# Layer 1 of a four-layer gated model: attention loop rebuilt, with the expert routing inside it

### What does this kernel compute?

```python
for layer in range(4):
    x = x + tanh(g_xattn[layer]) * attention[layer](layernorm(x), ctx)
    x = x + tanh(g_ffn[layer]) * ffn[layer](layernorm(x))

# attention of layer 1: 16 heads of 128, 64 keys
q = rmsnorm((h @ Wq).reshape(B, 64, 16, 128)) * gq
k = rmsnorm((ctx @ Wk).reshape(B, 64, 16, 128)) * gk
v = (ctx @ Wv).reshape(B, 64, 16, 128)
y = softmax(q @ k.T / 128 ** 0.5) @ v          # per head
return y.reshape(B, 64, 2048) @ Wo

# experts of layers 0 to 2: route each token to its best two of 8
logits = h @ Wr
top_logits, top_idx = top_k(logits, 2)
weights = softmax(top_logits)
out = sum over the two: weights * (silu(h @ Wg[e]) * (h @ Wu[e])) @ Wd[e]
```

### What was edited?

- `normed_attention` (layer 1) is written anew. Products go round three banks (`ring`), and all transposes use one. The squares and their sums are made by ScalarE in one instruction per head with an accumulated output, and so are the exponentials, which read the scores and the negated maximum directly; VectorE no longer sums squares, subtracts the maximum or sums the exponentials.
- Each engine runs its own fixed list of tasks, each with a fixed lag in tiles, over 16 + 7 steps.
- `routing` does layer 1's routing tile by tile inside that loop; the stage behind the loop stays for layers 0 and 2 (`route_part`).
- The values of layers 1 and 3 take 64 context rows and 64 rows of probabilities per product, with even and odd heads in different halves of the array and different banks.
- There are two scratch buffers; the second is cleared by ten DMAs in layer 0's attention loop. Expert blocks are stored from GpSimd's queue, loaded from SyncE's. Layer 2's attention weights are loaded by ScalarE's queue as layer 1's experts start.

```diff
-        def moe_part(layer, key, hid, nw):
+        def route_part(layer, key, nw):
...
+        def expert_part(layer, key, hid):
...
                     def load_rows(j):
                         if j >= RING:
                             sp.wait_ge(sem(x_turned), at(x_turned, j - RING, 1))
...
+                    for j in range(NB):
+                        load_rows(j)
+
+                @block.gpsimd
+                def _(pool):
                     def store_rows(j):
...
+                        pool.wait_ge(sem(kept), at(kept, j, 1))
+                        pool.dma_start(scratch_blocks[layer % 2][r], rows_out[:, j % RING, :]).then_inc(rows_stored[j % RING], 16)
...
+        def routing(layer, key, nw, xn_r, xT_r):
...
+            def pe_turn(pe, i, bank):
+                pe.wait_ge(sem(applied), at(applied, i, 1))
+                for k in range(KC):
+                    mm = pe.transpose(bank[:, k * P:(k + 1) * P], xn_r[:, i % XR, k * P:(k + 1) * P], ident[:, :])
+                return mm
...
+            def pe_logits(pe, i, bank):
...
+                for k in range(KC):
+                    mm = pe.matmul(bank[:, 0:EXPERTS], xT_r[:, i % 2, k, :], wr[:, k, :], start=(k == 0), stop=(k == KC - 1))
+                return mm.then_inc(sem(logits), 1)
...
+            def pe_rank(pe, i, bank):
+                pe.wait_ge(sem(chosen), at(chosen, i, 1))
+                pe.matmul(bank[:, 0:EXPERTS], earlier[:, :], small(i, 64, EXPERTS), start=True, stop=False)
+                return pe.matmul(bank[:, 0:EXPERTS], ones[:, :], carried[:, i, :], start=False, stop=True).then_inc(sem(ranked), 1)
...
+            def pool_scatter(pool, i, n):
+                pool.wait_ge(sem(slotted), at(slotted, i, 1))
...
+                pool.indirect_dma_start(scratch[layer % 2], bass.IndirectOffsetOnAxis(slots_i[:, n, i:i + 1].bitcast(U32), 0),
+                                        xn_r[:, i % XR, :], None).then_inc(scattered[i % XR], 16)
...
+                if key == "l0x" and 2 <= i < 12:
+                    sp.dma_start(pieces(scratch[1])[:, i - 2, :], ffn_w[:, 8192:8192 + ZEROS]).then_inc(other_cleared, 16)
...
+            steps = TILES + 7
...
+            ring = [bank_p[0], bank_p[1], bank_t[1]]
...
+                    def values(i, g):
...
+                        for b in range(2):
+                            for a in range(2):
+                                half = slice(a * SEQ, (a + 1) * SEQ)
+                                mm = pe.matmul(values_bank(g, a)[:, b * 256:(b + 1) * 256], c_rows[i % 2][half, b, :],
+                                               PT[half, g, :, b * SEQ:(b + 1) * SEQ], start=True, stop=True)
...
+                    for n in range(steps):
+                        on(turn_probs, n - 5, 1)
+                        on(turn, n - 4, 1)
+                        on(project, n - 4, 4)
+                        on(turn, n - 4, 2)
+                        on(project, n - 4, 5)
+                        on(values, n - 5, 1)
...
+                        on(sum_heads, n - 4, 0)
+                        on(turn, n - 3, 0)
+                        on(project, n - 3, 3)
...
                     def square(i, j):
...
-                        act.activation(stage[:, j % 2, :], bank_p[j % 2][:, :], ACT.Square).then_inc(sem(sq), 1)
...
+                        for h in range(4):
+                            ins = act.activation(stage[:, j % 2, h * P:(h + 1) * P], bank[:, h * P:(h + 1) * P], ACT.Square,
+                                                 accum_out=ssq[:, 4 * j + h:4 * j + h + 1])
...
-                        act.activation(E[:, g, :, :], E[:, g, :, :], ACT.Exp, scale=score_scale).then_inc(sem(ex), 1)
+                        act.wait_ge(sem(smx), at(smx, i, g + 1))
+                        for h in range(8):
+                            ins = act.activation(E[:, g, h, :], bank_s[g][:, h * SEQ:(h + 1) * SEQ], ACT.Exp,
+                                                 bias=smax[:, g, 0, h:h + 1], accum_out=ssum[:, g, 0, h:h + 1])
...
         def masked_attention(layer, key, m, w2, score_scale):
...
                         for a, c in enumerate((c_even, c_odd)):
-                            mm = pe.matmul(banks_o[n][:, a * 256:(a + 1) * 256], c[:, b, :],
-                                           PT[:, g, :, b * SEQ:(b + 1) * SEQ], start=True, stop=True)
+                            half = slice(a * SEQ, (a + 1) * SEQ)
+                            mm = pe.matmul(banks_o[2 * g + a][:, b * 256:(b + 1) * 256], c[half, b, :],
+                                           PT[half, g, :, b * SEQ:(b + 1) * SEQ], start=True, stop=True)
```

More of the change, by code:

```diff
@@ L32 @@
 DRAWN = 4
+XR = 4
 LISTING = 14
@@ L114, in flamingo_kernel, with pieces @@
         block_no = sb("block_no", [1, NB])
-        scratch = nc.dram_tensor("expert_rows", (SCRATCH_BLOCKS * P, DIM), F32, kind="Internal").ap()
-        scratch_blocks = scratch.rearrange("(r p) d -> r p d", p=P)
+        scratch = [nc.dram_tensor(f"expert_rows_{n}", (SCRATCH_BLOCKS * P, DIM), F32, kind="Internal").ap() for n in range(2)]
+        scratch_blocks = [one.rearrange("(r p) d -> r p d", p=P) for one in scratch]
+        def pieces(one):
+            return one.rearrange("(p r) d -> p (r d)", p=P).rearrange("p (a b) -> p a b", b=ZEROS)
         small = {
@@ L630, in moe_part @@
+        def expert_part(layer, key, hid):
+            chunks = -(-hid // P)
+            wgu = [view(ffn_w, k * EXPERTS * 2 * hid, EXPERTS, 2 * hid) for k in range(KC)]
+            wd = [view(ffn_w, KC * EXPERTS * 2 * hid + c * EXPERTS * DIM, EXPERTS, DIM) for c in range(chunks)]
+            rows_of = [min(P, hid - c * P) for c in range(chunks)]
             S = counted
@@ L640, in _ @@
                 def _(sp):
-                    sp.wait_ge(scattered, 16 * 2 * TILES * (layer + 1))
+                    for r in range(XR):
+                        sp.wait_ge(scattered[r], 16 * 2 * (TILES // XR) * (layer + 1))
                     def load_rows(j):
@@ L742, in copy_hidT @@
                             .then_inc(sem(hT), 1)
+                    if layer == 1:
+                        load_next(act, key)
                     copy_rowsT(0)
@@ L789, in draw_rows @@
                 pool.wait_ge(sem(summed), at(summed, i - DRAWN, 2))
[L790 to L794, removed]
+            pool.indirect_dma_start(drawn_rows[:, i % DRAWN, n, :], None, scratch[(blocks_run[0] - 1) % 2],
+                                    bass.IndirectOffsetOnAxis(slots_i[:, n, i:i + 1].bitcast(U32), 0))\
+                .then_inc(rows_drawn[i % DRAWN], 16)
         def take_rows(dve, i):
@@ L925, in _ @@
                     for i in range(DRAWN):
-                        draw_rows(pool, i)
+                        for n in range(2):
+                            draw_rows(pool, i, n)
                 @block.tensor
@@ L990, in absorb_part, with normed_attention, in_turn, job_bank @@
             block_ends(pairs)
-        def normed_attention(layer, key, wq, wk, w2, score_scale):
+        def normed_attention(layer, key, wq, wk, w2):
             jobs = 8
             in_use.append(summed)
-            s = ln_signals()
             S = counted
[L1000 to L1006, removed]
-            y, added = S("y_ready", 1), S("y_added", 1)
-            banks_o = [bank_o, bank_s[0], bank_o, bank_s[1]]
+            s = dict(stats=S("ln_stats", 1), var=S("ln_var", 1), aggr=S("ln_aggr", 1), rstd=S("ln_rstd", 1), xn=S("xn_ready", 1))
+            s["c"], s["ce"] = S("c_loaded", 16), [S("c_rows_loaded_0", 32, TILES // 2), S("c_rows_loaded_1", 32, TILES // 2)]
+            sqs, sqe, rn = (S(n, jobs) for n in ("squares_summed", "norm_eps", "norm_ready"))
+            smx, ex, rec, probs, p_turned, pT, scores = (S(n, 2) for n in (
+                "score_max", "exp_ready", "sum_inverse", "probs_ready", "probs_turned", "probsT_ready", "scores_ready"))
+            pv, oT = S("pv_ready", 2), S("pvT_copied", 2)
+            y, added = S("y_ready", 1), S("y_added", 1)
+            moe_key = "l1f"
+            r = routing(layer, moe_key, w_count[moe_key], E[:, 2:4, :, :].rearrange("p a b c -> p (a b c)")
+                        .rearrange("p (r d) -> p r d", d=DIM), PT[:, 2:3, :, :].rearrange("p a b c -> p (a b c)")
+                        .rearrange("p (r k t) -> p r k t", r=2, k=KC))
+            steps = TILES + 7
+            def in_turn(*places):
+                return {(kind, n - late, *j): place for place, (n, late, kind, *j) in enumerate(
+                    (n, *p) for n in range(steps) for p in places if 0 <= n - p[0] < TILES)}
+            turn_no = in_turn((4, "qk", 1), (4, "qk", 2), (4, "qk", 3), (4, "qk", 4), (4, "qk", 5), (4, "qk", 6),
+                            (4, "qk", 7), (3, "x"), (5, "route"), (3, "qk", 0))
+            job_no = in_turn((4, "qk", 4), (4, "qk", 5), (4, "qk", 6), (4, "qk", 7), (6, "logits"), (6, "rank"),
+                            (3, "qk", 0), (3, "qk", 1), (3, "qk", 2), (3, "qk", 3))
```

(161 more changed lines are left out.)

473 lines of the change are left out of this document (238 added, 235 removed).

### What does the profiler show before the change?

The page is one execution under the profiler, slowest core; times in us unless marked ns, Lnnn a source line. Parts: engine busy times, 40 slices in busy tenths (PEclk is TensorE's granted clock), DMA queues, the critical chain, the costliest instruction groups (busy, mean ns, idle before and its releaser), DMA issues. The chain is left out here.

```text
span 2168.5 us, 32499 instructions
## 1 busy us (share of the span) xinstructions
PE 1760.0 (81%) x11092; PEld 1254.3 (58%) x11092; DVE 1315.1 (61%) x3022; ACT 653.7 (30%) x1452; POOL 670.7 (31%) x770
## 2 busy tenths in 40 slices
PE   3888874877999999998399477777659889999986
PEld 2445544654666565666365244444536689999975
DVE  1788874345666666666333589988623465565653
ACT  1334330333343334332033233333113322222211
POOL 2566546014343433332500345443420111100000
PEclk9888875898999999999599688888579999999986
DMA  9200014333000000000222400000422210000001
GB/s 367 91 4 6 4 40 155 110 102 95 18 12 15 18 18 12 6 7 20 93 89 82 151 19 18 14 19 2 143 85 88 71 31 24 25 22 13 11 3 39
DMA packets 101364, 116.34 MB, mean 54 GB/s; under 512 B 19402, under 2 KB 92500, under 8 KB 99156
## 3 DMA queue, kind: packets, MB, share of 16 engines
q1 hardware_dynamic: 88192, 70.99, 10.6%
q0 software_dynamic: 9216, 25.18, 3.6%
q10 hardware_dynamic: 3796, 18.09, 2.1%
HBM read 66.51 MB, written 47.71 MB: 53 GB/s over the span
## 5 line engine op out<-in xcount | busy, mean ns | idle before, releaser
L791 POOL DMA_INDIRECT drawn_rows<-expert_rows,slots_i x96 | 93.7, 976 | 383.6 <-DMA expert_rows<-qk_all 224.7
L1696 PE MATMUL bank_s<-qk_all,o_all 128*64 128x512 f32 x384 | 146.7, 900 | 70.9 <-DVE E L1948 51.2
L759 DVE SCALAR_TENSOR_TENSOR E<-E,bank_p 128x128 f32<-128x128 f32 (+2 forms) x117 | 40.9, 349 | 243.6 <-ACT E L727 243.6
L678 PE MATMUL bank_p<-ffn_w,E 128*128 x468 | 175.1, 498 | 4.9 <-DVE qn L764 3.5
L1636 POOL TENSOR_TENSOR qk_all<-o_all,head_mask 128x512 f32<-128x512 f32 (+1 forms) x64 | 112.9, 1784 | 132.9 <-ACT o_all L1800 98.1
L1202 POOL TENSOR_TENSOR rnorm<-ssq_e,minus_half 128x4 f32<-128x4 f32 x128 | 133.0, 1039 | 10.0
L1214 DVE TENSOR_REDUCE ssq<-stage 128x4 f32<-128x512 f32 x128 | 87.8, 686 | 64.9 <-ACT stage L1143 57.0
L1028 PE MATMUL bank_p<-attn_w,xcT 128*128 128x512 f32 x256 | 123.9, 607 | 0.6 <-ACT xcT L1136 0.6
L1345 PE MATMUL bank_p<-xcT,attn_w 128*128 128x128 f32 x1024 | 123.0, 279 | 1.2 <-ACT xcT L1421 1.2
L1345 PEld LDWEIGHTS bank_p<-xcT,attn_w 128*128 128x128 f32 x1024 | 119.5, 194 | 3.6 <-ACT xcT L1421 1.8
L213 POOL TENSOR_TENSOR var<-mv,ln_eps 128x1 f32<-128x1 f32 x64 | 17.5, 273 | 335.2 <-DVE mv L195 335.1
(11 more groups left out here) (328 smaller groups left out, 4001.6 us busy)
## 6 DMA issues: line engine op xcount, KB each, us to landing
expert_rows<-ffn_w ACTq DMA_DIRECT2D x1, 17280.0 KB, 46.7
PT<-expert_rows SPq DMA_DIRECT2D x117, 128.0 KB, 2.0
expert_rows<-qk_all SPq DMA_DIRECT2D x117, 128.0 KB, 1.7
c_tok<-in_ctx_dram SPq DMA_DIRECT2D x64, 64.0 KB, 1.9
attn_w<-in_L_xattn_Wq_dram SPq DMA_DIRECT2D x2, 2048.0 KB, 8.1
attn_w<-in_L_xattn_Wo_dram SPq DMA_DIRECT2D x2, 2048.0 KB, 15.2
ffn_w<-in_L_ffn_Wd_dram SPq DMA_DIRECT2D x3, 1024.0 KB, 11.9
ffn_w<-in_L_ffn_wi_dram SPq DMA_DIRECT2D x4, 512.0 KB, 27.5
```

The costliest lines, as they stand in the source:

```text
L678: mm = pe.matmul(bank_p[j % 2][:, 0:2 * hid], rowsT[:, j % 2, k, :], wgu[k][:, e, :], start=(k == 0), stop=(k == KC - 1))
L791: pool.indirect_dma_start(drawn_rows[:, i % DRAWN, n, :], None, scratch, bass.IndirectOffsetOnAxis(slots_i[:, i // GROUP, n, i % GROUP:i % ...
L1696: mm = pe.matmul(bank_s[g % 2][rows, :], qkT_n[:, f, rows], kb[:, f, b, h0:h0 + 8, :], start=True, stop=True)
```

### How long did it take before?

| | |
|---|---|
| median of three runs | 2169.13 us |
| profiled execution: its time, its span | 2170.22 us, 2168.5 us |
| mean granted clock | 0.884 of full speed |
| busy over the span: TensorE, VectorE, ScalarE, GpSimd | 81%, 61%, 30%, 31% |

### Did it help?

The edit saved 5.9% of the run time.

The kernel after takes 2041.32 us (2039.14 to 2043.96, four runs) against 2169.22 us before: a ratio of 0.9412, 95% interval 0.9396 to 0.9429, 127.9 us less. Its profiled execution spans 2042.1 us.

A forecast was written before the change was run, and what follows sets the result against it. The prediction took layer 1's attention loop to be bound by TensorE, with only 8% of its time left to better overlap. Routing 46, loop 16 and layer 3 22 summed to 84 us less: 2085 us, range 2048 to 2128.

The forecast's parts named there:

- the routing stage: Behind layer 1's attention loop: with routing and scatters moved inside, 46 of 64 us go, 18 us remain.
- The loop's term: Layer 1's attention loop: a tile falls from 31.4 to about 30.4 us, 16 us in all.
- Layer 3: Layer 3's attention loop: values in the same halved form give up to 27 us, of which 22 counted.
- TensorE's floor: Layer 1's loop: TensorE's least time per tile stays near 29.5 us, after value savings and added routing.
- VectorE's relief: Layer 1's loop: 8 us less VectorE work, together with three product banks, brings a tile to about 30.4 us.
- Values in two halves: Layer 1's value passes: two 64-row passes run side by side, giving back 1.7 us a tile.
- The way to the other side: Layer 1's loop: 0.4 us readouts raise ScalarE to about 36 us a tile, ending near 2195 us; slower 0.06.

### Why was the prediction right in direction and too small?

The forecast was 84 us less, 2085 us, with a range down to 2048; 2041 us was measured. The direction held, and one term of the sum, the routing stage (46 forecast, 44.6 measured). The loop's term, counted at 16 us, was in truth the largest, 64 us: mis-sized by a factor of four. Layer 3 gave 6.6 us in place of 22, and the stretch up to layer 1's attention 13.7 us for which the sum had no term.

**Main cause.** Layer 1's attention loop gives the largest part, 64 of 126 us, because TensorE no longer waits there for VectorE, and the third product bank, in the order of tasks made for it, is what this hangs on. A tile went from 31.4 to 27.3 us, though routing was added to it. With the ring cut back to two banks and nothing else changed, a tile takes 31.6 us, as before, the loop's stretch 533.0 us against 528.4 before, and the kernel 2112.8 us; TensorE's products then stand 36.5 of 400 us until VectorE has normalised a job out of its bank. Undoing the bank alone thus takes back the loop's whole gain. The third bank in the old order was not run, so how much the new order adds to it stays open.

The waits themselves stand in the rows of TensorE's transposes (PE are the products, PEld their weight loads; behind the second bar stands the idle time before them in us, and what ended it). Before, in 494 to 1003 us, first of the normalised copies, then of the probabilities:

```profile
L1039 PE MATMUL bank_t<-ident,qn 128*128 128x128 f32 x512 | 81.9, 283 | 35.4 <-DVE qn L1221 35.1
L1039 PEld LDWEIGHTS bank_t<-ident,qn 128*128 128x128 f32 x512 | 57.1, 141 | 82.8 <-DVE qn L1221 77.6
L1055 PE MATMUL bank_s<-ident,E 128*128 128x128 f32 x124 | 20.8, 292 | 10.7 <-DVE E L1242 10.7
L1055 PEld LDWEIGHTS bank_s<-ident,E 128*128 128x128 f32 x124 | 13.3, 143 | 25.9 <-DVE E L1242 25.9
```

After, in 475 to 940 us, the same weight loads:

```profile
L1226 PEld LDWEIGHTS bank_t<-ident,qn 128*128 128x128 f32 x512 | 61.9, 143 | 32.0 <-issue 23.9 <-DVE qn L1452 3.3
L1243 PEld LDWEIGHTS bank_s<-ident,E 128*128 128x128 f32 x128 | 15.1, 144 | 9.1 <-issue 7.9
```

Before, the weight loads stood 103.5 us for VectorE; after, 3.3 us for the normalised copies.

**The step that failed: TensorE's floor.** The prediction took the floor of a tile from TensorE's busy share (432 of 469 us, so 28.9 of 31.4 us and "8% left"), took 1.7 us off for the halves and added 2 for routing, and let the loop gain 1 us a tile, 16 us in all. The measured 27.3 us lie below that floor of some 29.5, so the busy time was not all work. Ends of matmuls are modelled, and a group followed by a short gap counts as busy to its modelled end: in the timeline before, the pitch of two value passes is 0.43 us (1000.14 to 1000.57), while the row gives them 0.60 us busy. In the rows above, the matmuls show 45.8 us of waits for VectorE, 2.8 us a tile, and their weight loads 103.5 us, 6.4 us a tile. Weight loads overlap the products (those issued at 1000.36 belong to the passes at 1000.57), so not all of their idle time costs something. What a tile really needs follows from two runs on the kernel after. Without routing it took 26.4 us, and full-height values cost 0.9 us more, so the old tile's work is about 26.4 + 0.9 = 27.3 us. The loop before waited some 4.1 us a tile, where the busy row left room for 2.5. The Trainium skill, "Perfetto Trace Analysis", section Identifying the Most-Contended Engine, calls matmul busy time a poor measure of how close TensorE is to its limit and names the busy share of weight loads as one to use instead. This case agrees: weight loads were busy 61% of the loop before (287 of 469 us) and 68% after (272 of 400 us), at a granted clock of 1.00 and 0.99, which shows more room than 92% busy did. The reason that the Trainium skill gives there, that pipelined instructions look smaller in the trace, points the other way from this case, where the recorded 0.60 us is longer than the pitch.

**VectorE's relief: 28 us for the part that was tried.** The prediction named three banks and 8 us a tile less work for VectorE together. With the sums of squares put back on VectorE (5.5 of the 8 us), in the better of two orders, the kernel took 2069.4 us, 28 us more than after, against 71.5 us for the bank. The two prices overlap: together they exceed the loop's 64 us. In that run VectorE is busy 273 of 400 us and TensorE still waits for it, so the longer chain over one engine more seems to cost, not a full engine. In the worse order, each sum two jobs ahead of the normalisation that frees a bank, the same work took 2213.3 us, more than the kernel before. The rest of the relief, the exponentials' subtractions and sums, was not tried alone.

**Routing inside the loop: right in sum.** Of 64 us behind the loop 46 were to go; 44.6 went (64.0 to 19.4 us). The 2 us a tile that routing was to cost TensorE proved too much: with routing put behind the loop a tile was 0.9 us shorter, and the kernel took 2071.8 us, so the move is worth 30 us net.

**Values in two halves: right mechanism, too large.** Two passes were to run side by side and give back 1.7 us a tile. They do start together, and inside a group a pair follows every 0.21 us, half of 0.43; but a group's two ends take longer, so that eight take 1.06 us where 0.86 would be half, and the products beside a group take up to 0.10 us more. Full-height products in layer 1 cost 0.9 us a tile, 15.8 us in the loop's stretch and 23.6 us over the kernel, of which the part outside the loop is not explained. The Trainium skill, "TensorEngine Tiling (Array Packing)", section PSUM Pressure under its gotchas, says that different row tiles write to different banks of PSUM. This kernel does so, and that is what moved the next term.

**Layer 3: the gain turned into a wait.** Of 22 us counted 6.6 came. TensorE's timeline of after in layer 3, from the last value passes to `sum_heads`:

```profile
1804.81 0.38 PE L1603 MATMUL bank_t<-PT,c_even 64*128 64x256 f32 x1
1804.82 0.38 PE L1603 MATMUL bank_t<-PT,c_odd 64*128 64x256 f32 x1
1805.85 7.42 PE L1624 MATMUL bank_y<-attn_w,o_all 128*128 128x256 f32 x32 [0.66 <-DVE o_all L1730]
```

and of before:

```profile
1925.31 0.60 PE L1375 MATMUL bank_t<-PT,c_odd 128*128 128x256 f32 x2
1925.74 7.07 PE L1396 MATMUL bank_y<-attn_w,o_all 128*128 128x256 f32 x32
```

The 16 passes end some 1.6 us sooner, but a bank now holds one parity of heads of both sequences, so VectorE can copy it only after both products. TensorE first idles 0.66 us for that copy (0.8 counted from the pitch of the passes), and then `sum_heads` takes 7.42 us in place of 7.07. A tile of layer 3 went from 20.57 to 20.13 us (308.5 and 302.0 us between first and last addition, over 15). In layer 1 the order has other work for TensorE between values and `sum_heads`. That layer 3 lacks only such work is read from the traces; no run tried it.

**Stores on another queue: not counted, worth 12 us.** The prediction gave the move of the expert stores no term. In the timeline before, SyncE's queue issues a load and a store in turn every 2.2 us, and layer 0's 39 blocks follow at 81.2 / 38 = 2.1 us; after, loads stand alone on that queue and a block takes 66.0 / 38 = 1.7 us. With the stores back on SyncE's queue alone the kernel took 2053.2 us and layer 0's blocks 80.8 us, while layers 1 and 2, with blocks of 2.8 us and more, hardly moved. The Trainium skill, "DMA: Bandwidth & Descriptors", section Issuing engines are not separate DMA queues, says that issuing from several engines saves only the sequencer's time to start a transfer, usually small beside the transfer. The measurement agrees on what is saved; it was not small here, 1.1 us a start against a landing time of 2.0 us.

**The way to the other side did not come.** ScalarE was to be overloaded, with 36 us a tile, by readouts of 0.4 us, a figure that stood on no row. A readout is recorded with 0.22 us, and it overlaps the next head: starts at 480.78, 481.04 and 481.29 us are 0.26 us apart, readout included. ScalarE is busy 286 of 400 us, 19.5 us a tile, under TensorE's time.

### What carries over to other kernels?

A TensorE row that reads 92% busy in a stage of many short groups can hide more waits than its idle time shows (here 4.1 us a tile behind 2.5); before a floor is taken from it, compare the pitch of like instructions with the busy time given to them, and read what the weight loads wait for. Where a chain over several engines returns a buffer to TensorE, count how many products can stand in that chain: a third bank, in an order that keeps three jobs in flight, was worth 71 us of 2041, and one engine's step more in the chain cost 28 us with that bank in place. What halving a TensorE task gives back depends on what the order puts behind it: 0.9 us a tile in layer 1, 0.44 in layer 3 with the same products.

### What did the runs show of the hardware that was not expected?

- A squaring activation of 128 columns with its accumulator readout goes at a pitch of 0.26 us, though the two records are 0.28 and 0.22 us long. Four of them take 1.0 us at that pitch, where one of 512 columns takes 0.60.
- Two value passes on 64 rows each, in different halves of the array and different banks, start within 0.01 us of each other; a pair follows every 0.21 us inside a group, against 0.43 us for two passes at full height, but eight took 1.06 us against 1.72, a gain of 1.6 and not 2, because the group's first and last pair take 0.1 us more.
- SyncE's queue starts a transfer with a block number read from memory only every 1.1 us, though the row of a start is 0.33 us long; with the stores on GpSimd's queue and the loads alone on SyncE's, a block of layer 0 ran every 1.7 us.
